# First-layer scores as row-tiled float32 matmuls from SBUF, and the first layer's quantised chunks finished on VectorE

**Profile.** One profiled execution on the slowest core, in us unless ns is written; L12 is line 12 of the kernel. 1 busy time (PEld: TensorE's weight loads), 2 busy tenths in 40 slices (PEclk: granted clock), 3 DMA queues, 4 the chain that ended last, 5 costly groups with the idle time before them and its releaser, 6 DMA issues.

```text
span 321.4 us, 4463 instructions; the slowest of 8 cores (312.4 to 321.4 us)
## 1 busy us (share of the span) xinstructions
PE 254.3 (79%) x1584; PEld 135.4 (42%) x1584; DVE 219.7 (68%) x398; ACT 175.0 (54%) x283; POOL 128.2 (40%) x105
## 2 busy tenths in 40 slices
PE   0599999647874959599969988489899999659573
PEld 0247467325541724247659667122222222433351
DVE  2954568999989796989985887214718261467935
ACT  3782875424310148564552543299799999218420
POOL 4057645844535274636352556205050514004300
PEclk9999999769967697979979999699999999778967
DMA  6977578992000070000000446750120000000001
GB/s 106 296 225 218 154 224 239 309 241 66 2 0 0 4 203 6 0 2 0 3 0 0 132 127 154 133 84 0 65 62 6 3 0 0 0 3 0 0 0 65
DMA packets 14643, 25.15 MB, mean 78 GB/s; under 512 B 1686, under 2 KB 10902, under 8 KB 13846
## 3 DMA queue, kind: packets, MB, share of 16 engines
q1 hardware_dynamic: 14620, 24.86, 28.9%
HBM read 19.61 MB, written 5.24 MB: 77 GB/s over the span
## 4 chain that ended last, share of the span: by engine, by line
PE 50%; DVE 22%; DMA 9%; issue 8%; ACT 3%; POOL 3%; SPq 3%; DVEq 0%; POOLq 0%
PE psum L1969 9%; PE psum L1959 8%; PE psum L1166 6%; PE psum L691 4%; DMA k_stack<-linear_parts 3%; DMA w_qkvu<-in_w_qkvu 3%; PE psum L697 2%; PE psum L1655 2%; PE psum L757 2%; PE psum L1456 2%; PE psum L1665 2%; PE psum L1933 2%; PE psum L1193 2%; DVE hidden L1523 2%; DVE scored L887 2%
## 5 line engine op out<-in xcount | busy, mean ns | idle before, releaser
L1990 ACT ACTIVATE prob<-psum 128x1024 f32<-128x1024 f32 x64 | 61.7, 1025 | 9.5 <-PE psum L1959 9.0
L1959 PE MATMUL psum<-q_stack,k_stack 128*128 128x512 f16 x128 | 34.7, 397 | 5.1 <-DMA q_stack<-query_parts 4.2
L1166 PE MATMUL psum<-xT,w_first 128*128 128x512 f16 x128 | 32.7, 411 | 4.0 <-DVE hidden L1328 2.4
L1969 PE MATMUL psum<-prob,v_all 128*32 128x512 f32 x256 | 33.8, 604 | 1.0 <-DVE tq_scale L561 1.0
L691 PE MATMUL psum<-xT,w_qkvu 128*128 128x512 f32 x48 | 22.9, 629 | 12.0 <-DMA w_qkvu<-in_w_qkvu 12.0
L1382 POOL TENSOR_TENSOR total<-total,square_h 128x512 f32<-128x512 f32 x14 | 21.0, 1500 | 20.3 <-ACT square_h L1229 20.0
L597 POOL TENSOR_TENSOR tq_diff<-tq_mag,tq_raw 128x1024 f32<-128x1024 bf16 x4 | 8.6, 2148 | 47.1 <-DVE tq_mag L587 47.1
L1959 PEld LDWEIGHTS psum<-q_stack,k_stack 128*128 128x128 f16 x128 | 10.3, 100 | 39.3 <-ACT prob L1990 25.1
L561 DVE TENSOR_SCALAR tq_scale<-psum 128x512 bf16<-128x512 f32 x8 | 5.5, 690 | 28.6 <-PE psum L547 28.6
L597 POOL TENSOR_TENSOR tq_gate<-tq_mag,tq_wb 128x1024 bf16<-128x1024 bf16 x6 | 12.8, 2125 | 29.4 <-DVE tq_mag L587 29.4
L739 PE MATMUL psum<-scored,v_pad 128*32 128x128 f32 x256 | 15.2, 313 | 11.5 <-DVE scored L887 11.4
(11 more groups left out here) (215 smaller groups left out, 578.8 us busy)
## 6 DMA issues: line engine op xcount, KB each, us to landing
linear_parts<-parts SPq DMA_DIRECT2D x24, 128.0 KB
tq_raw<-in_w_gu SPq DMA_DIRECT2D x4, 512.0 KB, 11.2
tq_raw<-in_w_proj SPq DMA_DIRECT2D x4, 512.0 KB, 6.0
q_stack<-linear_parts SPq DMA_DIRECT2D x4, 384.0 KB, 6.0
k_stack<-linear_parts SPq DMA_DIRECT2D x4, 384.0 KB, 6.7
k_stack<-key_parts SPq DMA_DIRECT2D x12, 128.0 KB, 3.9
xT<-in_xT SPq DMA_DIRECT2D x2, 512.0 KB, 9.1
w_qkvu<-in_w_qkvu SPq DMA_DIRECT2D x2, 512.0 KB, 10.6
```

The lines of the kernel that those rows point to most:

```text
L1166: m = e.matmul(out, M.w_in[:, k, col:col + P], M.xT[:, g, part, k, :], start=first, stop=last, skip_group_check=True)
L1959: m = e.matmul(pairs[r][:, h * N:(h + 1) * N], A.k_stack[:, u, pair, kb * P:(kb + 1) * P], A.q_stack[:, u, pair, h, :], start=True, stop=T ...
L1969: m = e.matmul(out_bank(n)[j * HP:(j + 1) * HP, :], v_all[:, kb, u * HU + j, :], A.prob[:, n % 3 * 2 + j // 2, j % 2 * N:(j % 2 + 1) * N], ...
L1990: e.activation(A.prob[:, buf, :], pairs[k % 3][:, :], ACT.Exp, scale=SCORE_SCALE).then_inc(signals["a_exp"], 1)
```

**Timings so far.**

| | before |
|---|---|
| median of 3 runs | 322.12 us (321.54 to 323.95) |
| profiled execution, its own time | 323.21 us |
| its span on the slowest core | 321.4 us (cores: 312.4 to 321.4) |
| granted TensorE clock, mean of each core | 0.894 to 0.921 |
| busy: PE, DVE, ACT, POOL | 254.3, 219.7, 175.0, 128.2 us |

**Task.**

```python
qkvu = x @ W_qkvu.T                      # x: 4 x 1024 x 256
q, k, v, u = jnp.split(qkvu, 4, axis=-1)
q, k = _silu(to_heads(q)), _silu(to_heads(k))          # 16 heads of 16
# per block: scores inside it, decayed and masked, and the carried state
qk  = jnp.einsum('bhmd,bhsd->bhms', qi, ki) * diag_decay
out = einsum(qi * q_decay, kv) + einsum(qk, vi)
o = o * rsqrt(mean(o * o) + EPS);  o = u * o;  return o @ W_out.T

w = w_fp32.astype(jnp.bfloat16); w_g = w.reshape(-1, 64)
scale = jnp.clip(jnp.mean(jnp.abs(w_g), -1, keepdims=True), 1e-08, None)
q = jnp.clip(jnp.round(w_g / scale), -1, 1)
w_hat = (q * scale).reshape(w.shape)
return w + (w_hat - w)                   # difference, then sum, in bfloat16
```

**Modification.** The scores are made by float32 matmuls straight from the projected q and k in SBUF. A head has 16 rows of a block, and a matmul takes 32 rows: two heads. So VectorE writes each q block twice, once with the odd heads' rows set to zero and once with the even ones' (a multiplication by a column of 0 and 1), and one matmul of 32 x 128 keys against 32 x (2 x 128) queries gives both heads' scores. Four such matmuls, on rows 0, 32, 64 and 96, each into a PSUM bank of its own, make a unit: 8 heads of one chunk. VectorE takes the four banks out in one operation of 128 x 1024. The split into parts, the trip through DRAM and the stacks with their memsets go. Segment 1's projections now lie between segment 0's scores, three quantiser steps follow each unit, the projections have a ring of two PSUM banks, not three, and the difference and the sum of each quantised chunk are VectorE's.

```diff
 def linear_steps(quant):
-    ahead = list(projections(1))
-    for n, piece in enumerate([*projections(0), *ahead[:2 * KB]]):
-        work(piece)
-        if n in (3, 4):
-            steps.append(("fetch", 0, n - 3))
+    for n, piece in enumerate(projections(0)):
+        steps += piece
+        if n > KB + 2:
+            quantise(1)
     steps.append(("main",))
...
-        steps += [("score", s, *pairs[0]), ("score", s, *pairs[1])]
...
+        pieces = [[], [], [], *outs] if s else proj
+        steps.append(("score", s, *units[0]))
+        for n, (half, c) in enumerate(units):
...
+            steps.append(("weigh", s, half, c))
...
+            quantise(3)
...
-    ring = Ring((5, 6, 7))
+    ring = Ring((6, 7))
...
# quant_dve, phase "sign"; the same two operations leave quant_pool for layer 0
+                if not layer:
+                    _, dst, at = tq_chunks(layer)[c]
+                    dve.wait_ge("tq_signed", n)
+                    e.tensor_tensor(t.diff[:, s], t.mag[:, s], t.wb[:, s], ALU.subtract).then_inc(signals["tq_diff"], 1)
+                    dve.wait_ge("tq_diff", n)
+                    e.tensor_tensor(dst[:, at:at + W], t.wb[:, s], t.diff[:, s], ALU.add).then_inc(signals["tq_done"], 1)
...
# linear_pe, "score"
-                    for j in range(HU):
-                        h = 2 * j + par
-                        m = e.matmul(bank[n % 3][:, j * P:(j + 1) * P], L.k_stack[:, half, h, c * P:(c + 1) * P],
-                                     L.q_stack[:, half, h, c * P:(c + 1) * P], start=True, stop=True, skip_group_check=True)
+                    for j in range(HU):
+                        rows = slice(j * HP, (j + 1) * HP)
+                        m = e.matmul(bank[j][:, 0:2 * P].rearrange("p (a t) -> p a t", a=2), L.kT[rows, z, half, c * P:(c + 1) * P],
+                                     L.q_pair[rows, z, half, :, c * P:(c + 1) * P], start=True, stop=True, skip_group_check=True)
...
# linear_act, "qk": the copies of the parts
-                    e.activation(L.parts[:, n % 4, 0, :], out, ACT.Copy).then_inc(signals["qk_hi"], 1)
-                elif kind == "qk_rest":
-                    e.activation(L.parts[:, n % 4, 1, :], L.rest[:, n % 2, :], ACT.Copy).then_inc(signals["qk_mid"], 1)
...
# linear_dve
-            for stack in (L.q_stack, L.k_stack):
-                e.memset(stack[:, :, :, :].bitcast(F32), 0.0).then_inc(signals["zero_stack"], 1)
...
-                    e.tensor_tensor(L.rest[:, n % 2, :], out, L.parts[:, n % 4, 0, :], ALU.subtract).then_inc(signals["qk_rest"], 1)
+                    if blk < KB:
+                        for par in range(2):
+                            m = e.tensor_scalar(L.q_pair[:, s % 2, blk, par, :], L.qT[:, s % 2, blk, :], const[:, C_PAR + par:C_PAR + par + 1], None, ALU.mult)
...
-                    e.tensor_tensor(L.scored[:, n % 3, :].rearrange("p (h t) -> p h t", h=HU), bank[n % 3].rearrange("p (h t) -> p h t", h=HU),
-                                    L.decay[:, at:at + HU, :], ALU.mult).then_inc(signals["s_decayed"], 1)
+                    e.tensor_tensor(L.scored[:, n % 2].rearrange("p j a t -> p j (a t)"), psum[:, 0:HU * N].rearrange("p (j n) -> p j n", n=N)[:, :, 0:2 * P],
+                                    L.decay[:, half * HB:(half + 1) * HB, :].rearrange("p (j a) t -> p j (a t)", a=2), ALU.mult).then_inc(signals["s_decayed"], 1)
...
# linear_pool: the third part, and quant_pool
-                    e.tensor_tensor(L.parts[:, n % 4, 2, :], L.rest[:, n % 2, :], L.parts[:, n % 4, 1, :], ALU.subtract).then_inc(signals["qk_lo"], 1)
...
# linear_sp: the stores of the parts and the loads of the stacks
-                        e.dma_start(part_d[s, blk, at].rearrange("d h t -> h d t"), L.parts[:, n % 4, c, :]).then_inc(signals[f"lin_part{n % 4}"], 16)
...
-                            e.dma_start(stack[to, half], parts.rearrange("c d h t -> (c d) h t")).then_inc(signals[f"lin_stack{half}"], 16)
```

More of the change, by code:

```diff
@@ L92 @@
     "out_done": "stores of the output",
-    "eps_set": "memsets of small constants", "zero_v": "memset of the padded values", "zero_stack": "memsets of the stacks", "lin_slopes": "negated slopes",
+    "eps_set": "memsets of small constants", "zero_v": "memset of the padded values", "lin_slopes": "negated slopes",
     "lin_karg": "exponents of the keys' decay", "lin_exp": "decays before the mask", "lin_mask": "masked decays", "lin_tables": "the other decays", "lin_ones": "ones of the quantiser's groups",
-    "qk_sum": "products of a block of queries or keys", "qk_silu": "their Silu", "qk_hi": "first part", "qk_rest": "rest after it", "qk_mid": "second part", "qk_lo": "third part",
-    "lin_part0": "a block's parts in DRAM, slot 0", "lin_part1": "slot 1", "lin_part2": "slot 2", "lin_part3": "slot 3",
-    "lin_stack0": "stacks loaded, first half of the heads", "lin_stack1": "second half", "q_decayed": "decayed queries",
+    "qk_sum": "products of a block of queries or keys", "qk_silu": "their Silu", "q_masked": "queries with every second head's rows zero", "q_decayed": "decayed queries",
     "v_sum": "products of a tile's values", "v_set": "values in SBUF", "u_sum": "products of the gates", "u_set": "gates in SBUF",
@@ L219, in outputs, with quantise @@
             yield [("y", s, i + 1), ("add", s, i)]
[L221 to L226, removed]
-    ahead = list(projections(1))
-    for n, piece in enumerate([*projections(0), *ahead[:2 * KB]]):
-        work(piece)
-        if n in (3, 4):
-            steps.append(("fetch", 0, n - 3))
+    def quantise(n):
+        steps.extend(quant[:n])
+        del quant[:n]
@@ L233, in linear_steps @@
+    for n, piece in enumerate(projections(0)):
+        steps += piece
+        if n > KB + 2:
+            quantise(1)
     steps.append(("main",))
     pending = []
+    units = [(half, c) for half in range(KB) for c in range(GRP)]
     for s in range(SEGS):
-        proj = (list(projections(s + 1)) if s else ahead[2 * KB:]) if s + 1 < SEGS else []
+        proj = list(projections(s + 1)) if s + 1 < SEGS else []
         outs = list(outputs(s - 1)) if s else []
-        pieces = proj[:3] or [[], [], []]
@@ new lines, in linear_steps @@
+        steps.append(("score", s, *units[0]))
+        for n, (half, c) in enumerate(units):
+            left = len(units) - n
+            take = -(-len(pieces) // left)
+            for piece in pieces[:take]:
+                steps += piece
+            pieces = pieces[take:]
+            if n + 1 < len(units):
+                steps.append(("score", s, *units[n + 1]))
+            steps.append(("weigh", s, half, c))
+            if n == 0:
+                steps += pending
+                pending = [("meansq", s - 1)] if s else []
+            elif pending:
@@ L251, in linear_steps @@
                 steps += pending
                 pending = []
[L253 to L260, removed]
+            quantise(3)
+            if c == GRP - 1:
                 pending = [("gate", s, half)]
-                if s + 1 < SEGS:
-                    steps.append(("fetch", s + 1, half))
@@ L318, in program @@
         w_second = sb("w_second", [P, MB * D], BF16)
-        pairs = [whole.enter_context(nc.psum_tensor(f"psum{i}", [P, 2 * N], F32)) for i in range(4)]
-        bank = [pairs[i // 2][:, i % 2 * N:(i % 2 + 1) * N] for i in range(8)]
-        part_d = nc.dram_tensor("linear_parts", [SEGS, 2 * KB, PARTS, HD, HB, T], BF16, kind="Internal").ap()
+        psum = whole.enter_context(nc.psum_tensor("psum", [P, 8 * N], F32))
+        pairs = [psum[:, i * 2 * N:(i + 1) * 2 * N] for i in range(4)]
+        bank = [psum[:, i * N:(i + 1) * N] for i in range(8)]
         k_part_d = nc.dram_tensor("key_parts", [QK_PARTS, D, S], F16, kind="Internal").ap()
@@ L669, in lin_take, with o_bank @@
             return bank[lin_ring.bank(*key)]
+        def o_bank(half):
+            return bank[HU + half]
         def value_columns(s, c, h):
@@ L714, in linear_pe @@
                 elif kind == "score":
[L715 to L718, removed]
+                    s, half, c = a
+                    z = s % 2
+                    pe.wait_ge("s_decayed", lin.nth("score", *a))
+                    pe.wait_ge("q_masked", KB * s + half + 1)
+                    pe.wait_ge("qk_silu", lin.nth("qk", s, KB + half) + 1)
                     for j in range(HU):
-                        h = 2 * j + par
-                        m = e.matmul(bank[n % 3][:, j * P:(j + 1) * P], L.k_stack[:, half, h, c * P:(c + 1) * P],
-                                     L.q_stack[:, half, h, c * P:(c + 1) * P], start=True, stop=True, skip_group_check=True)
+                        rows = slice(j * HP, (j + 1) * HP)
+                        m = e.matmul(bank[j][:, 0:2 * P].rearrange("p (a t) -> p a t", a=2), L.kT[rows, z, half, c * P:(c + 1) * P],
+                                     L.q_pair[rows, z, half, :, c * P:(c + 1) * P], start=True, stop=True, skip_group_check=True)
```

(59 more changed lines are left out.)

58 lines of the change are left out of this document (21 added, 37 removed).

**Forecast.** VectorE was taken to bound the linear attention from about 50 us, some 90% busy. Gains of 2 (VectorE's work), 6.5 (earlier scores) and 2.5 us (clock), about 11 us, gave 311 us, range 302 to 320.

**Effect.** The edit saved 1.1% of the run time.

The changed kernel takes 318.21 us (median of 4 runs, 317.64 to 318.66) against 321.83 us for the kernel before on the same chip (median of 4). The ratio is 0.9885, with a 95% interval of 0.9845 to 0.9926: 3.6 us or 1.1% faster, where about 11 us was forecast. The profiled execution took 317.64 us, its span on the slowest core is 315.9 us, and the cores' mean clocks are 0.930 to 0.947. It is core 1 that is slowest now; before it was core 7.

A forecast was written before the change was run, and what follows sets the result against it.

The forecast's parts named there:

- the earlier start as idle time filled: Linear attention: segment 0's scores start near 30 us, not 37, so VectorE fills 6 to 7 idle us; counted as 6.5.
- VectorE's work: Linear attention: after everything removed, added and returned, VectorE's work shrinks by about 2 us.
- evictions: Scores taken from PSUM by VectorE: 16 twice as wide replace 32 of 682 ns, 19.5 us for 21.0.
- masked copies: Eight masked copies of q, added on VectorE for the scores: about 3 to 5 us.
- the finish: Quantiser's difference and sum: twelve bfloat16 operations of the 681 ns kind, added on VectorE, 8.2 us.
- what returns when GpSimd falls silent: VectorE's rescaling of a chunk: 1,450 ns mean, 350 ns where GpSimd rests, so some 5 us return.
- The wait for the stacks: The 10.8 us wait goes, but VectorE was busy during most of it, so nothing counted for it alone.
- The clock: A denser TensorE keeps its full clock longer; the last projection may return 2 to 3 us, counted as 2.5.
- The four row tiles overlap: Score matmuls on TensorE overlap, 0.66 us a unit; if serial, 1.7 us, 17 us more and 327 us in total.

The follow-up runs named there:

- the finish alone moved: The kernel before with only the first layer's quantiser difference and sum moved from GpSimd to VectorE, scores still from the stacks: 320.16 us, ratio 0.9947.
- the scores' part alone: The changed kernel with the first layer's quantiser difference and sum given back to GpSimd: 321.31 us, ratio 0.9946 to the kernel before.

**Why the prediction was wrong.**

The forecast was 311 us, from 302 to 320, by a sum of about 11 us. The direction and the range hold; the size does not: 3.6 us were measured (318.21 against 321.83 us, ratio 0.9885, interval 0.9845 to 0.9926). The main cause of what was measured is that VectorE had less work and, in the new order, stood idle no longer than before. From 20 us to the start of the MLP it was busy 3.1 us less (69.7 against 72.7 us, mean of the cores), idle as long as before (19.6 us both times), and the MLP started 3.1 us earlier. Three runs bear on this. With the difference and the sum given back to GpSimd, VectorE was 2.5 us busier and the MLP started 1.6 us later. With segment 1's q and k blocks projected ahead of the scores, as before the change, VectorE was busy only 68.3 us but idle 24.1, and the MLP started at 112.3 us, as in the kernel before: without the new order less work gave nothing in this stage. With the quantiser's difference reduced to one column in the changed kernel, VectorE was busy 4.1 us less and the MLP started 3.2 us earlier, so most of a saving on VectorE comes through. These stage figures come from one profiled execution of each kernel; by whole times the first two have ratios of 0.9946 and 0.9919 with intervals that overlap the changed kernel's.

**The step that failed: the earlier start as idle time filled.** The forecast counted 6.5 us because segment 0's scores would start near 30 us and not at 37, and VectorE would fill as much of its idle time. The first score eviction starts at 34.5 us instead of 38.6 (mean of the cores). VectorE's idle time ahead of it shrank by 1.4 us, and behind it the idle time grew by 1.4 us. Two things were overlooked. ScalarE takes the quantiser's first steps in between the values' evictions, about 2 us for a chunk, in order. And the TensorE time of segment 1's q and k blocks, some 7 us, was moved, not removed: the blocks now lie between the scores. The stretch from first to last score eviction grew by 2.0 us. Three reorderings of the changed kernel tell how little the start decides by itself. With segment 1's q and k blocks ahead of the scores the start was 7.5 us later and the MLP only 3.1, which is what the order is worth in the stage, where the forecast had 6.5. With the first quantiser steps behind the values the scores started 1.9 us earlier and the kernel lost all or most of its gain (ratio 0.9982, interval 0.9934 to 1.0030), as VectorE then had nothing to fill TensorE's time with and was idle 3.7 us more. With the blocks spread one to a unit VectorE's idle time was 19.7 us, elsewhere. What would shorten that idle time without adding to VectorE's work remains open. The ring of two PSUM banks for the projections, which was of three, and the spread of the later quantiser steps were not tried by themselves.

**VectorE's work: the size about right, the sum behind it not.** The forecast had it shrink by about 2 us; it shrank by 3.1. But the forecast's own terms (6 and 1.5 us removed, 4 and 8.2 added, 5 returned) add up to 0.3 us, not 2, so that this came close is in part luck. The terms: evictions 19.5 us, as forecast; masked copies 4.0 (3 to 5); the finish 9.0 (8.2). The term that was too small is what returns when GpSimd falls silent.

**The finish on VectorE pays for itself, and it is about half of the gain in the stage.** The forecast let some 5 us return from GpSimd's silence against 8.2 us moved, a loss of 3 us by itself. In the mean of the cores the rescaling of a chunk fell from 1,166 to 488 ns (4.1 us for six chunks; the 1,450 ns that the forecast went by is core 7's mean), its neighbour from 967 to 493 ns (2.8 us), and an operation on one column from 2.05 to 0.16 us. That is 8.8 us back for 9.0 us moved. Where GpSimd rests the rescaling takes 412 to 423 ns, not the 350 of the forecast. With the finish alone moved, the kernel before ran at a ratio of 0.9947 (0.9905 to 0.9990) and its MLP started 1.9 us earlier; with the scores' part alone the ratio was 0.9946 (0.9902 to 0.9990) and the MLP 1.4 us earlier. The Trainium skill, GPSIMD Engine Reference, section Specifications, says that GpSimd shares its SBUF interfaces with VectorE and contends with it where VectorE's instruction has two SBUF inputs or runs in a mode that uses two ports. The trace of before fits this for the rescaling, though it does not show its mode: it ends 0.3 us after the GpSimd operation it meets. The evictions, which have one SBUF input and one in PSUM, did not become longer beside GpSimd (1,217 ns with it at work, 1,218 in the changed kernel). The timeline of the kernel before, core 7 (start us, us):

```profile
64.91 2.17 POOL L599 TENSOR_TENSOR w_first<-tq_wb,tq_gate 128x1024 bf16<-128x1024 bf16 x1
65.03 2.33 DVE L568 TENSOR_SCALAR tq_scale<-tq_scale 128x1024 bf16<-128x1024 bf16 x1
```

**The wait for the stacks counts for nothing alone: right for the kernel before.** There VectorE was busy 8.84 us of the 10 from 70 to 80 us (core 1). With the finish alone moved, VectorE came to that wait sooner and was busy only 4.29 us of them. There the transfer, 13.3 us on the chain, did bind on this core; in the mean of the cores the idle time of the stage rose by 0.4 us.

**The clock: over-sized.** The forecast took 2.5 us from a denser TensorE. The granted clock of the stretch from the first score eviction to the MLP did rise, 0.80 to 0.91 in the mean of the cores, but VectorE sets most of that stretch, and only the tail behind the last score eviction, where TensorE projects out, became shorter, by 1.0 us. In that tail the granted clock was 0.63 to 0.72 before and 0.88 to 0.90 after.

**The four row tiles overlap: right.** A unit of eight records takes 0.64 us at full clock, where 0.66 was assumed and 1.7 feared. The Trainium skill, TensorEngine Tiling (Array Packing), section Tiling Modes, says that different tiles can execute weight loads and matmuls in parallel; the trace agrees.

The sum as it came out, in the stage: 4.1 us at the start, minus 2.0 in the stretch, plus 1.0 in the tail, 3.1 us. In the profiles the part behind the MLP's start is another 1.1 us shorter (205.1 to 204.0 us, mean of the cores); over the six other kernels that part, the same in all, ran from 203.8 to 206.1 us, so this is within its scatter.

**What to carry to other kernels.**

Where one engine is some 90% busy, add up its busy and its idle time over the whole stage and ask of each part of a change which of the two it lowers: an earlier start that moves another engine's work into the stage may only move the idle time, and work that fills gaps may be the very work that delays the start. Then add up the terms once more: here the stated terms did not give the stated sum. An operation of GpSimd can cost VectorE more than its own chain shows, so a move to VectorE should be costed with what VectorE's neighbours get back, from the mean of several cores and not from the slowest alone. Before counting a removed wait, ask whether it was hidden, and before counting on its absence, whether a faster engine would uncover it.

**What the runs showed of the hardware that was not expected.**

- VectorE's one-input bfloat16 operation of 128 x 1024 (the rescaling) took 412 to 423 ns where GpSimd was silent and up to 2.36 us where it met one of GpSimd's two-input bfloat16 operations (2.1 us each). Moving 12 such operations of GpSimd, 26 us in all, cost VectorE 9.0 us of its own and still left it 2.5 us less busy (72.2 to 69.7 us in the stage, with the new scores). Evictions from PSUM with one input in SBUF took the same time either way (1,217 and 1,218 ns).
- A float32 unit of four matmuls of 32 rows x 256 columns on four row tiles took 0.64 us at full clock, hardly more than one of its records (0.49 us in the mean, lower clock included), and 1.24 us at a granted clock of 0.50.
- The tail behind the last score eviction, with the same matmuls in it, took 11.8 us at a granted clock of 0.90 (the changed kernel, core 0) and 13.0 us at 0.80 (the changed kernel with the old order of the projections, core 5).
